# Values copied by two engines, a projection over more PSUM banks, other orders, and loads issued by GpSimd

## What was changed

It touches the second layer alone. Each bank of values is copied by two engines: ScalarE takes the even heads' 64 partitions, VectorE the odd ones. The projection's twelve steps go over `PB`, which adds the two `VB` banks and `OB[2]` again to the first six, so that the next image's units find their banks through `BANK_OF`. VectorE and ScalarE get new orders: transposes of the second half come ahead of the centring, and value copies, spreads and transposes are interleaved with the residual sums. GpSimd scales the softmax earlier. `load_for_norm` moves from SyncE to GpSimd: loads 0 and 1 are issued behind the saves of unit 2, then two loads (four DMA issues) behind each second norm. A unit now waits for all of its values.

```diff
+        PB = OB[0:6] + [OB[2]] + VB + OB[3:6]
+        AFTER = [None] * 6 + [2, None, None, 3, 4, 5]
+        BANK_OF = [0, 1, 6, 9, 10, 11]
+        VB_USES = [7, 8]
...
-        def act_spread(act, i, g, hp, k):
-            for last in range(2):
+            for last in (range(2) if last is None else (last,)):
...
                 if kb >= 2:
                     pe.wait_ge(v_ready, V_BANKS * (2 * i + g) + kb - 1)
+                    pe.wait_ge(v_odd, V_BANKS * (2 * i + g) + kb - 1)
                 elif g == 0:
-                    at(pe, v_ready, V_BANKS * 2 * i - 1 + kb)
+                    at(pe, res_done, LEAD + PROJ * (i - 2) + VB_USES[kb] + 1)
...
+        def values_of(g, kb, par):
+
+            n0 = V_TILES * g + VB_TILES * kb
+            n1 = min(n0 + VB_TILES, V_TILES * (g + 1))
+            rows64 = slice(64 * par, 64 * par + 64)
+            return (vbd[rows64, n0:n1, :, HD * par:HD * (par + 1)],
+                    VB[kb % 2][rows64, 0:(n1 - n0) * CH].rearrange("p (n h d) -> p n h d", h=NHP, d=HD))
+
         def act_values(act, i, g, kb):
             act.wait_ge(v_raw, V_BANKS * (2 * i + g) + kb + 1)
             if kb == 0:
                 at(act, o_raw, NU * UB * (i - 1) + NU // 2 * UB * (g + 1))
-            n0 = V_TILES * g + VB_TILES * kb
-            n1 = min(n0 + VB_TILES, V_TILES * (g + 1))
-            for par in range(2):
-                rows64 = slice(64 * par, 64 * par + 64)
-                copy = act.activation(vbd[rows64, n0:n1, :, HD * par:HD * (par + 1)],
-                                      VB[kb % 2][rows64, 0:(n1 - n0) * CH]
-                                      .rearrange("p (n h d) -> p n h d", h=NHP, d=HD), ACT.Copy)
-            copy.then_inc(v_ready, 1)
+            dst, src = values_of(g, kb, 0)
+            act.activation(dst, src, ACT.Copy).then_inc(v_ready, 1)
+
+        def dve_values(dve, i, g, kb):
+            dve.wait_ge(v_raw, V_BANKS * (2 * i + g) + kb + 1)
+            if kb == 0:
+                at(dve, o_raw, NU * UB * (i - 1) + NU // 2 * UB * (g + 1))
+            dst, src = values_of(g, kb, 1)
+            dve.tensor_copy(dst, src).then_inc(v_odd, 1)
...
         def pe_unit(pe, i, u):
             g = u // 3
-            pe.wait_ge(v_ready, V_BANKS * (2 * i + g) + (3 if u % 3 == 0 else V_BANKS))
+            pe.wait_ge(v_ready, V_BANKS * (2 * i + g + 1))
+            pe.wait_ge(v_odd, V_BANKS * (2 * i + g + 1))
             pe.wait_ge(t_ready, KINDS * NHP * (2 * i + g) + (KINDS if u % 3 == 0 else KINDS * NHP))
             for b in range(UB):
                 k = UB * u + b
                 if k < 6:
-                    pe.wait_ge(res_done, LEAD + PROJ * i - 5 + k)
+                    pe.wait_ge(res_done, LEAD + PROJ * (i - 1) + BANK_OF[k] + 1)
...
-        def pe_proj(pe, i):
+        def pe_proj(pe, i, front):
             pe.wait_ge(y_ready, WRAPS * (i + 1))
             for j in range(PROJ):
                 r0 = 2 * (j // 3)
                 tiles = ([(r0, 0), (r0, 1)], [(r0, 2), (r0 + 1, 2)], [(r0 + 1, 0), (r0 + 1, 1)])[j % 3]
-                if j >= 6:
-                    pe.wait_ge(res_done, LEAD + PROJ * i + j - 5)
+                if AFTER[j] is not None:
+                    pe.wait_ge(res_done, LEAD + PROJ * i + AFTER[j] + 1)
+                if PB[j] in VB:
+                    kb = V_BANKS - 2 + VB.index(PB[j])
+                    last = i + 1 if front else i
+                    pe.wait_ge(v_ready, V_BANKS * (2 * last + 1) + kb + 1)
+                    pe.wait_ge(v_odd, V_BANKS * (2 * last + 1) + kb + 1)
                 for kc in range(3):
...
-                        mm = pe.matmul(OB[j % 6][64 * half:64 * half + 64, tokens],
...
                 r = rb[:, pr % 2, j % 3, :]
-                dve.scalar_tensor_tensor(out=r, in0=OB[j % 6][:, 0:ROW], scalar=bp[:, j % 3 % 2:j % 3 % 2 + 1], in1=r,
+                dve.scalar_tensor_tensor(out=r, in0=PB[j][:, 0:ROW], scalar=bp[:, j % 3 % 2:j % 3 % 2 + 1], in1=r,
...
-            def load_for_norm(i, n):
-                at(sp, xn_raw, NORMS * i + n - 1)
-                sp.sem_inc(passed, 1)
-                if n == 0:
-                    at(sp, a_raw, JP * i)
-                    sp.sem_inc(passed, 1)
-                c, first = n % NC, 2 * (n // NC)
-                for k in range(2):
-                    sp.dma_start(rows[:, c, :, WIN * k:WIN * (k + 1), :].rearrange("p w r n -> p w (r n)"),
-                                 x1[bass.ds(i, 1), CH * c:CH * (c + 1), (first + k) * ROW:(first + k + 1) * ROW]
-                                 .rearrange("a p (w n) -> (a p) w n", w=NWIN)).then_inc(x_loaded[c], 16)
...
             def image(i, front, norms):
-                if norms:
-                    load_for_norm(i + 2, 0)
-                    load_for_norm(i + 2, 1)
                 load_for_residual(i, 0)
                 load_for_residual(i, 1, front)
-                if norms:
-                    load_for_norm(i + 2, 2)
-                    load_for_norm(i + 2, 3)
                 store(i, 0)
-                if norms:
-                    load_for_norm(i + 2, 4)
                 load_for_residual(i, 2)
-                if norms:
-                    load_for_norm(i + 2, 5)
                 store(i, 1)
-                if norms:
-                    load_for_norm(i + 2, 6)
                 load_for_residual(i, 3)
-                if norms:
-                    load_for_norm(i + 2, 7)
                 store(i, 2)
                 store(i, 3)
 
             sp.wait_ge(zeroed, ZEROED)
-            for i in range(2):
-                for n in range(NORMS):
-                    load_for_norm(i, n)
...
+            def load_for_norm(i, n):
+                if n > 1:
+                    pool.wait_ge(xn_raw, NORMS * i + n - 1)
+                    pool.sem_inc(passed, 1)
+                elif n == 0:
+                    at(pool, a_raw, JP * i)
+                    pool.sem_inc(passed, 1)
+                c, first = n % NC, 2 * (n // NC)
+                for k in range(2):
+                    pool.dma_start(rows[:, c, :, WIN * k:WIN * (k + 1), :].rearrange("p w r n -> p w (r n)"),
+                                   x1[bass.ds(i, 1), CH * c:CH * (c + 1), (first + k) * ROW:(first + k + 1) * ROW]
+                                   .rearrange("a p (w n) -> (a p) w n", w=NWIN)).then_inc(x_loaded[c], 16)
+
+            def norm_image(i):
+                for n in range(NORMS):
+                    pool_norm(pool, i, n)
+                    if n % 2 and n + 1 < NORMS:
+                        load_for_norm(i, n + 1)
+                        load_for_norm(i, n + 2)
...
             pool.wait_ge(zeroed, ZEROED)
+            load_for_norm(0, 0)
+            load_for_norm(0, 1)
             pool.wait_ge(normed, 10)
-            for n in range(NORMS):
-                pool_norm(pool, 0, n)
+            norm_image(0)
             pool_wrap_xn(pool, 0)
             pooling(0)
-            for n in range(NORMS):
-                pool_norm(pool, 1, n)
+            load_for_norm(1, 0)
+            load_for_norm(1, 1)
+            norm_image(1)
             for hp in PAIRS_IN_TURN:
...
                 pool_wait_unit(pool, i, 2)
                 pool_save(pool, 0, 2 * NM, 1)
                 pool_save(pool, 0, 3 * NM, 2)
+                if norms:
+                    load_for_norm(i + 2, 0)
+                    load_for_norm(i + 2, 1)
+                if front:
+                    pool_scale(pool, i + 1, 2)
...
                 pool_add(pool, i, 0, NM, 0)
                 pool_add(pool, i, 0, 2 * NM, 1)
                 if front:
-                    pool_scale(pool, i + 1, 2)
+                    pool_scale(pool, i + 1, 0)
                 pool_wait_unit(pool, i, 5)
                 pool_add(pool, i, 0, 3 * NM, 2)
                 pool_wrap_y(pool, i)
                 if front:
-                    pool_scale(pool, i + 1, 0)
                     pool_scale(pool, i + 1, 1)
                 if norms:
-                    for n in range(NORMS):
-                        pool_norm(pool, i + 2, n)
+                    norm_image(i + 2)
...
+            def values_and_turn(i, g, i_turn, g_turn, hp):
+                for n, k in enumerate(ORDER):
+                    dve_values(dve, i, g, 2 * n)
+                    dve_turn(dve, i_turn, g_turn, hp, k)
+                    dve_values(dve, i, g, 2 * n + 1)
...
             def image(i, front, norms):
                 add(i, 0)
                 turn(i, 1, 2)
                 add(i, 1)
                 add(i, 2)
-                turn(i, 1, 0)
                 if front:
-                    for jp in range(2):
+                    values_and_turn(i + 1, 0, i, 1, 0)
+                else:
+                    turn(i, 1, 0)
+                turn(i, 1, 1)
+                if front:
+                    for jp in range(JP):
                         dve_centre(dve, i + 1, jp)
-                for n, k in enumerate(ORDER):
-                    dve_turn(dve, i, 1, 1, k)
```

(95 more changed lines are left out.)

## What the kernel has to compute

```python
def layer_1(x):                       # x [32, 56, 56, 192]
    xn = group_norm(x)                # 32 groups
    v = xn @ Wv                       # "values"
    patches = v at the 9 taps of a 3x3 window, at every second row and column   # [.., 9, 6, 32]
    pooled = xn.reshape(B, 28, 2, 28, 2, C).mean(axis=(2, 4))
    a = (pooled @ Wa + ba).reshape(B, 784, 6, 9, 9) * 32 ** -0.5               # "logits"
    a = softmax(a, axis=-1)
    out = einsum('bnhpq,bnqhd->bnphd', a, patches)
    y = the 9 results of each position, added back to their taps' places
    return x + y @ Wp + bp
```

## Where the time went without the edit

| | |
|---|---|
| median of 3 runs | 7321.88 us (7320.92 to 7322.51) |
| profiled execution: its own time | 7325.19 us |
| profiled execution: span, first to last instruction | 7323.4 us |
| busy in the span: PE, DVE, ACT, POOL | 90%, 70%, 58%, 26% |
| mean granted TensorE clock, whole span | 0.956 |
| 4250 to 7320 us (second layer): busy PE, DVE, ACT, POOL | 2546, 1813, 1958, 1329 us of 3070 us |
| 4250 to 7320 us: mean granted TensorE clock | 0.91 |
| loads for the norm: 512 of 147 KB each | 569,765 packets in all, 417,747 of them under 512 B |

### One profiled run, no edit

One profiled execution on the slowest core, in us unless ns is written; L12 is line 12 of the kernel. 1 busy time (PEld: TensorE's weight loads), 2 busy tenths in 40 slices (PEclk: granted clock), 3 DMA queues, 4 the chain that ended last, 5 costly groups with the idle time before them and its releaser, 6 DMA issues. The chain is left out here.

```text
span 7323.4 us, 187238 instructions
## 1 busy us (share of the span) xinstructions
PE 6566.9 (90%) x67716; PEld 5018.4 (69%) x67716; DVE 5147.1 (70%) x7926; ACT 4245.3 (58%) x11171; POOL 1929.6 (26%) x2511
## 2 busy tenths in 40 slices
PE   7999999999999999999999668888888888888887
PEld 5777777777777777777677457666666766666666
DVE  6787878888787888878787546556655565656555
ACT  4555555555555555555555356666666666666665
POOL 1111111111111111111111244444444444444442
PEclk9999999999999999999999888999989999899999
DMA  1212111121211112121111123233333333333233
GB/s 33 53 26 53 26 39 39 26 53 26 53 26 42 37 26 53 26 53 26 46 33 26 44 48 73 70 77 81 81 71 81 81 81 81 81 72 73 71 78 84
DMA packets 569765, 393.12 MB, mean 54 GB/s; under 512 B 417747, under 2 KB 566132, under 8 KB 566325
## 3 DMA queue, kind: packets, MB, share of 16 engines
q1 hardware_dynamic: 569396, 387.26, 21.6%
HBM read 233.02 MB, written 154.14 MB: 53 GB/s over the span
## 5 line engine op out<-in xcount | busy, mean ns | idle before, releaser
L358 POOL TENSOR_TENSOR prob<-prob,rtotal 128x1176 f32<-128x1176 f32 x256 | 559.1, 2184 | 3570.8 <-DVE rtotal L353 3570.8
L927 ACT ACTIVATE z<-a 32x126 f32<-32x126 f32 (+1 forms) x4608 | 1218.2, 296 | 273.8 <-DVE t L948 173.4
L948 DVE STREAM_TRANSPOSE t<-z 128x1536 f32<-128x1536 f32 x576 | 1010.7, 1782 | 405.0 <-ACT z L927 403.9
L240 PE MATMUL l_bank<-xn,wqkv 96*128 96x392 f32 (+1 forms) x3072 | 1080.0, 498 | 45.5 <-ACT q L251 41.9
L967 PE MATMUL l_bank<-wv,xn 96*64 96x96 f32 x14336 | 765.7, 277 | 272.7 <-ACT vbd L981 245.1
L1004 PE MATMUL l_bank<-t,vbd 128*64 128x144 f32 (+2 forms) x12288 | 840.3, 300 | 184.9 <-DVE rb L1098 109.9
L1004 PEld LDWEIGHTS l_bank<-t,vbd 128*64 128x64 f32 x12288 | 783.9, 143 | 250.4 <-DVE rb L1098 119.2
L967 PEld LDWEIGHTS l_bank<-wv,xn 96*64 96x64 f32 x14336 | 738.2, 160 | 295.4 <-ACT vbd L981 266.6
L240 PEld LDWEIGHTS l_bank<-xn,wqkv 96*128 96x128 f32 (+1 forms) x3072 | 569.7, 189 | 533.1 <-ACT q L251 62.0
L274 PE MATMUL l_bank<-wqkv,xn 96*128 96x192 f32 (+1 forms) x4096 | 782.3, 332 | 0.0
L392 ACT ACTIVATE pt<-l_bank 128x384 f32<-128x384 f32 x1024 | 474.7, 489 | 526.5 <-PE l_bank L367 526.2
(11 more groups left out here) (104 smaller groups left out, 9633.2 us busy)
## 6 DMA issues: line engine op xcount, KB each, us to landing
x<-in_x SPq DMA_DIRECT2D x32, 2352.0 KB, 13.0
x_scratch<-x SPq DMA_DIRECT2D x32, 2352.0 KB, 11.8
pooled<-x_scratch SPq DMA_DIRECT2D x512, 147.0 KB, 3.0
rb<-x_scratch SPq DMA_DIRECT2D x128, 392.0 KB, 3.5
out<-rb SPq DMA_DIRECT2D x128, 294.0 KB, 3.0
out<-rb SPq DMA_DIRECT2D x384, 98.0 KB, 2.7
rb<-x_scratch SPq DMA_DIRECT2D x256, 98.0 KB, 3.5
wqkv<-in_w_qkv SPq DMA_DIRECT2D x1, 436.5 KB
```

Of the source, the lines that this page charges most:

```text
L240: mm = pe.matmul(QK[n % 2][:, 0:ROW], wqkv[0:rows, kc, n * 128:(n + 1) * 128], xn[0:rows, s, kc, :, 0:NTOK], start=(kc == 0), stop=(kc == ...
L358: pool.tensor_tensor(pr, pr, rtotal[:, :].unsqueeze(2).broadcast_to([128, PAIRS * HEADS, NTOK]), ALU.mult).then_inc(prob_ready, 1)
L927: act.activation(diagonal, src[:, qy, p0:p1, :, :], ACT.Copy).then_inc(signal, 1)
L948: dve.transpose(t[:, hp, REGION[k]:REGION[k] + NCOL * 32].rearrange("p (y x l b) -> p x y b l", y=K, l=32, b=2), z[:, k, :].rearrange("p ( ...
```

## Measured

Run time went up by 1.1%.

The kernel after takes 7397.01 us (median of 4, 7391.73 to 7405.78) against 7321.4 us before (median of 4 too): ratio 1.0107, 95% interval [1.0094, 1.0121], slower by 76 us.

A forecast was written before the change was run, and what follows sets the result against it. No engine was always busy; TensorE was held by neighbours, 15.4 us a period (up to 477 us). After GpSimd's later norms, 6 us kept x 31 = 186 us gave about 7140 us, 8 times in 10 between 7040 and 7430.

The forecast's parts named there:

- a gain of 186 us: Second layer: 6 us of TensorE's waits kept in each of 31 periods, 31 x 6 = 186 us; chance of faster 0.66.
- the length of the norm phase and what covers it: GpSimd's norm phase: 4.2 + 3 x 9.1 = 31.5 us, 3 us later than before; TensorE then waits for normalised input.
- four issues of 1 us: GpSimd, each norm round: 4 us of issuing, estimated without a measured row, within a round of 9.1 us.
- The rival that the prediction named: GpSimd issue of 3 us: phase 55.5 us, 12 us x 31 lost, about 7690 us; chance of any slower result 0.27.
- 6 us of 15.4 us: TensorE's waits per period: copied values 8.3, residual sums 5.0, centred logits 2.1 us; 6 us of them counted as kept.
- The transposes ahead of the centring: Finishing the transposes first was to shorten TensorE's waits for centred logits, 2.1 us a period.
- The twelve-bank rotation: Was to let the first units start before the residual sums end; TensorE's waits for those sums were 5.0 us a period.
- The split copies: Were to halve each bank's copying and let the rest run beside it; TensorE's waits for copies were 8.3 us a period.

The follow-up runs named there:

- the control: Kernel before, loads on SyncE, stores of the first two row pairs from a constant tile, two residual loads freed of the stores' landing: 7312.19 us, ratio 0.9984.

## Review

### Why the prediction was wrong

The prediction was 7140 us, a gain of 186 us by its sum; the kernel became 76 us slower, 7397 us. That lies inside the stated range, 7040 to 7430 us, but the range was wide enough to hold both signs, and the forecast was a gain.

**The main cause is GpSimd's issuing of the loads.** Put alone into the kernel before, it made 7404 us out of 7324 us; taken out of the kernel after, it left 7320 us. It costs in two places. Ahead of the first projection two norm phases have nothing to hide behind: they grew from 21.5 and 21.2 us to 30.1 and 30.6 us, 18 us together, and with the loads alone moved the first projection starts 18 us later (4385.05 against 4366.8 us). Behind it, the loads cost 62 us in the kernel before (3018.6 against 2956.6 us to the end) and 68 us in the kernel after (3011.0 against 2943.2 us). Not all of this is waiting. With the loads alone moved TensorE was busy 39 us longer with the same 67,716 matmuls (6605.5 against 6566.9 us over the whole run, at a mean granted clock of 0.950 against 0.956); in the kernel after the loads made 8 us of busy time (6594.4 against 6586.1 us), and the rest was waiting.

**The step that failed on this side** was the length of the norm phase and what covers it. For each pair of norms the prediction took four issues of 1 us, a landing of 3.0 us and only one of the two norms, 2.1 us, behind them: 9.1 us a round and a phase of 31.5 us, 3 us longer than before. An issue measured 0.78 us, less than assumed. But both norms of a pair came behind both loads, and GpSimd waited 3.8 us for these: in the kernel with the loads alone moved a round was 3.1 + 3.8 + 4.2 = 11.1 us and a phase 37.1 us, 8.5 us more than before; in the kernel after a phase was 34.6 us, 6 us more. The norms left out of the sum, 3 x 2.1 = 6.3 us, are the largest part of the error; the prediction had itself counted eight of them, 17.1 us, before it summed. GpSimd's waits for loads did not grow, 10.9 us in this phase of 37.1 us against 11.5 us in the one before the change: what was added are the three rounds of issues, 9.4 us, in which it normalises nothing. Before, the wrapped input was ready about 29.8 us after a projection's start and the values that read it began at 35.1 us:

```profile
4847.52 17.43 PE L1087 MATMUL l_bank<-y,wp 128*64 128x392 f32 x144
...
4882.61 3.47 PE L967 MATMUL l_bank<-wv,xn 96*64 96x96 f32 x80
```

So 5 us were spare, less than the 8.5 us. The start of the layer, where nothing is spare, was not in the sum. The rival that the prediction named, an issue of 3 us, did not occur and was not needed. One thing stays open: the change also bunched the loads. Before, SyncE issued the third load as soon as the first norm was done; on GpSimd it stands behind the second. No run issued them from GpSimd one behind each norm, which might hide part of the issuing in the waits.

**That the longer norm phase is enough by itself was tested; that it alone binds is not shown.** Beside GpSimd's loads the stores land later, and the loads for the residual sums wait for them. With that wait taken away, with and without the loads on GpSimd (half of the output rows replaced by constants, traffic kept), the loads still cost 81 us (7392.9 against 7312.2 us), and TensorE then waited 111 us for the normalised input, against none in the control. With the stores as they are, TensorE is seen to wait for something else: with the loads alone moved it waited 140 us for residual sums (110 us before) and only 2.8 us for the normalised input, in the kernel after 144 us (97 us with the loads back on SyncE) and not at all for the normalised input. In the one period read with the loads alone moved, the units that wait for the sums and the wrap of the normalised input end within 0.3 us of each other. How much the later stores would cost with the norm phase short was not tried.

**The gain was mis-sized too.** The prediction counted 6 us of 15.4 us of waits an image as gained and kept. With the loads back on SyncE the rest of the change measured 0.9996 of the time before: nothing kept. Three steps of it:
- The transposes ahead of the centring were said to shorten the centring waits. They lengthened them, from 82 to 120 us in all: the first centring stood behind three transposes in VectorE's order, and TensorE waited 4.0 us for it in each image. With the centring put back between the transposes, 60 us came off (7336.6 us), and 53 us with the loads on SyncE (7266.5 against 7319.6 us).
- The twelve-bank rotation was said to let the first units start before the residual sums end. It does so for two of the first unit's three banks; the second unit's three are those of the projection's last three steps, so it still waits for the last sums, whose load waits for two stores. TensorE's waits ahead of the units were 138 us before and 151 us with the rest of the change and the loads on SyncE.
- The split copies do work: TensorE's wait for values fell from 235.5 to 136.4 us with the loads on SyncE. It did not vanish; both engines' copies still stand in order between spreads and transposes, which is the likely reason, though no run took them out.

With the loads on SyncE and the centring interleaved the kernel took 7266.5 us, 0.9923 [0.9907, 0.994] of the time before. That is what the copies, the banks and the other orders are worth together, 55 us, where the prediction expected 186 us after all losses.

### What to carry to other kernels

Price a DMA issue on an engine that also computes as work in that engine's order: here issues of 0.78 us each added 9.4 us to the phase that needs the data. A change that moves waits should be priced as a ring: list for every consumer when its last input comes and how much is spare, for each stretch, the unhidden start included. A reordering that lets one consumer run early makes another stand behind it, and the wait that it was to shorten may grow.

### What the runs showed of the hardware

A load issued by GpSimd occupies it for 0.78 us (512 issues, 400.1 us busy), and lands 4.5 us after its issue, against 3.0 us for the same load on SyncE (medians; GpSimd issued four at a time, SyncE two or four). The Trainium skill, "Perfetto Trace Analysis", section DMA Instruction — SWDGE (GPSIMD), says that such a row ends when the descriptors are written, not when the data has moved; the trace agrees in that the row ends after 0.78 us and the load lands 4.5 us after its issue.

```profile
L1201 POOL DMA_DIRECT2D pooled<-x_scratch x512 | 400.1, 787 | 778.5 <-PE l_bank L871 681.1
```

The same 77 MB went in 32,768 packets of 2353 B on the mean, while the hardware queue sent 401,408 fewer, and the DMA engines were less busy (4.4% and 15.4% for the two queues, 21.6% before); yet the loads landed later. Fewer packets and a lower DMA share were no sign of an earlier landing here.

A late start of the units can cost more than the wait itself, through the clock. In the kernel with the loads alone moved, the first 64 steps behind a wait of 3.39 us took 6.40 us at a mean granted clock of 0.56, close to the lower of the two levels (1.2 and 2.4 GHz); in the kernel before, behind 2.58 us, they took 3.67 us at a clock of 1.00. The length of the wait does not settle it: one period later in the kernel before they took 5.28 us at 0.69 behind a wait of 4.27 us, and one period later in the kernel after 3.67 us behind 3.14 us. The stretches are (us, busy times with counts, granted clock, DMA share, GB/s), first of the loads alone:

```profile
4896.00:4902.50 6.50, 6.40 (x64) 6.04 (x64) 1.08 (x3) 2.49 (x8) 4.63 (x9) 0.56 0.48 117
```

then of the kernel before:

```profile
4867.00:4875.00 8.00, 5.05 (x82) 4.78 (x84) 2.30 (x6) 4.24 (x16) 2.91 (x6) 1.00 0.94 223
```
